# Rotary rotation by shifted partitions, projections a unit ahead, and reciprocals through small transfers in an attention and expert layer

### Which function is being tuned?

```python
h = (emb[x] @ W + b) * sqrt(512)
qkv = layernorm(h) @ W_qkv.T + b_qkv            # per head: q, k, v of 32
rot = concatenate([-x[..., 16:], x[..., :16]])  # of q and of k
x = x * cos + rot * sin
attn = softmax(where(causal, -10000, q @ k.T / sqrt(32)), over j)
h = h + (attn @ v) @ W_out.T + b_out
...                                             # expert layer on layernorm(h), added to h
```

### What does the change do?

The weights of queries and keys are laid out so that a partition holds (dimension, head) instead of (head, dimension). The two halves of a head are then the two halves of the partitions, and the rotation reads one product in TensorE's bank with shifted partitions; the second product with swapped weights, and these weights (`wr`), go. A projection's high part, its copy and its low part lie in one tile of three rows, and one transfer for each head moves all 96 partitions of the stack. Unit order is by sequence first. Two of the four projections are made a unit ahead, the stacks are double-buffered by unit, and the maxima are spread at other fractions. The reciprocal of the sums is taken on a gathered tile of 128 x 16, which then goes through DRAM and back, spread over the partitions. All values are copied by ScalarE, and the output projection begins earlier in the last unit.

```diff
-                for r in range(2):                       # phase A, GpSimd
-                    for j in range(2):
...
-                            pool.tensor_copy(dst[:, :, k * HF:(k + 1) * HF], src[:, :, (1 - k) * HF:(2 - k) * HF]
-                                             ).then_inc(wr_ok, 1)
...
-                    act.activation(wq[:, 0, j * D:(j + 1) * D], pw[j][:, :], ACT.Copy).then_inc(wqh_ok, 1)
+                    act.activation(folded(0, j), fold_of(j), ACT.Copy).then_inc(wqh_ok, 1)
...
-        BEATS = 4
+        BEATS = 5
...
-            for p, (start, split) in enumerate(((0.0, 0.1), (0.12, 0.22), (0.35, 0.45), (0.55, 0.65))):
-                out += [(start, ("proj", n + 1, p)), (split, ("split", n + 1, p))]
-                out += [(split + 0.02 * (h + 1), ("top", n + 1, (p, h))) for h in range(HPG)]
-            out += spread(n + 1, scores_of(1, 0), 0.42, 0.66) + spread(n + 1, scores_of(1, 1), 0.66, 0.88)
+            if n == 0:
+                ends, at = (0.40, 0.64, 0.88), ((0.0, 0.08), (0.06, 0.16), (0.25, 0.35), (0.42, 0.52))
+            else:
+                ends, at = (0.27, 0.54, 0.88), (None, None, (0.06, 0.16), (0.28, 0.38))
+                out += [(0.01, ("send", n + 1, p)) for p in range(2)]
...
+            if not last:
+                for p, (start, split) in enumerate(((0.60, 0.70), (0.74, 0.84))):
+                    out += [(start, ("proj", n + 2, p)), (split, ("split", n + 2, p))]
+            out += spread(n + 1, scores_of(1, 0), *ends[0:2]) + spread(n + 1, scores_of(1, 1), *ends[1:3])
...
-        every = [(b, g) for g in range(GROUPS) for b in range(BATCH)]
+        every = [(b, g) for b in range(BATCH) for g in range(GROUPS)]
...
-                    for i, w in enumerate((wq, wr)):      # TensorE
-                        free(("proj", n, p), i)
-                        products(pe, ring_bank(("proj", n, p), i)[:, :],
-                                 [(w[:, 0, cols], rs[:, 0, at]), (w[:, 0, cols], rs[:, 1, at]),
-                                  (w[:, 1, cols], rs[:, 0, at])]).then_inc(turned, 1)
+                    free(("proj", n, p))
+                    products(pe, ring_bank(("proj", n, p))[:, :],
+                             [(wq[:, 0, cols], rs[:, 0, at]), (wq[:, 0, cols], rs[:, 1, at]),
+                              (wq[:, 1, cols], rs[:, 0, at])]).then_inc(turned, 1)
...
-                        act.activation(hi[:, u, :], rc[:, u, :], ACT.Copy).then_inc(hi_ok, 1)
-                    elif kind == "top":
-                        act.activation(dst, rc[h * DK:(h + 1) * DK, p % 2, :], ACT.Copy).then_inc(top_ok, 1)
-                    elif kind == "value" and what >= V_DVE:
+                        for dst in (high, copy):
+                            act.activation(dst.bitcast(F32R), rows, ACT.Copy).then_inc(hi_ok, 1)
+                    elif kind == "value":
...
+                        act.activation(sums[:, o % 2, :], acc[1][:, :], ACT.Copy).then_inc(sum_out, 1)
...
-                            dve.tensor_tensor(dst[:, u, :], ring_bank((kind, n, p), i)[:, :],
-                                              cs[:, i, k * QB:(k + 1) * QB], ALU.mult).then_inc(rotated, 1)
+                        dve.tensor_tensor(rows, out[:, :], cs[:, 0, at], ALU.mult).then_inc(rotated, 1)
+                        for a in range(2):
+                            here, there = (slice(i * P // 2, (i + 1) * P // 2) for i in (a, 1 - a))
+                            dve.tensor_tensor(sines[there, :], out[here, :], cs[here, 1, at], ALU.mult
+                                              ).then_inc(rotated, 1)
...
-                        dve.reciprocal(sums[:, r * w:(r + 1) * w], sums[:, r * w:(r + 1) * w]).then_inc(rec_ok, 1)
+                    elif kind == "norm" and what[1] == "rec":
+                        dve.wait_ge(few_in, 16 * half_no(n, what[0]) + 16)
+                        dve.reciprocal(few[:, :], few[:, :]).then_inc(rec_ok, 1)
...
+                            sp.dma_start(dst.bitcast(F32), src[h:P:HPG, :, :]).then_inc(stacked[what][u], 16)
+                    elif kind == "norm":
...
+                            sp.dma_start(few[:, :], sums[0:P:DK, o % 2, :].rearrange("h (q c) -> h q c", q=DK)
+                                         ).then_inc(few_in, 16)
...
+                            sp.dma_start(t["recs"][o].rearrange("(p c) -> p c", p=P), few[:, :]).then_inc(rec_out, 16)
...
+                            sp.dma_start(sums[:, o % 2, :], src).then_inc(rec_in[o % 2], 16)
```

More of the change, by code:

```diff
@@ L50, in phase_a @@
 def phase_a(nc, t, keep):
-    ident, rt, rs, wq, wr, w2 = (keep[n] for n in ("ident", "rt", "rs", "wq", "wr", "w2"))
+    ident, rt, rs, wq, w2 = (keep[n] for n in ("ident", "rt", "rs", "wq", "w2"))
     with ExitStack() as ctx:
@@ L535, in phase_b @@
         e = [pair[:, 0, :, :], pair[:, 1, :, :], keep["e_room"]]
[L536 to L539, removed]
+        pvs = sb("pvs", [P, 2, QB], F32)
+        sums = sb("sums", [P, 2, QB], F32)
+        few = sb("few", [P, HPG * QB // P], F32)
+        rot = [keep["turned"], sb("rot", [P, 3, QB], F32)[:, :, :]]
         set_ = sem("set")
@@ L564, in phase_b @@
         sum_out = sem("sum_out")
+        few_in = sem("few_in")
         rec_ok = sem("rec_ok")
+        rec_out = sem("rec_out")
+        rec_in = [sem(f"rec_in{u}") for u in range(2)]
         norm = sem("norm")
@@ L572, in phase_b @@
         rt, w2 = keep["rt"][0:EMBX, :, :], keep["w2"]
-        wh, wl = ([q3t[:, 0, r, c, :] for c in range(DC)] for r in range(2))
+        wh, wl = ([rs[:, r, c * D:(c + 1) * D] for c in range(DC)] for r in range(2))
         order = [*range(TPB), *range(TPB + SPB, TILES), *range(TPB, TPB + SPB)]
@@ L660, in beside @@
         def beside(n):
-            out = spread(n, scores_of(0, 0), 0.02, 0.30) + [(0.36, ("maxima", n, 0))]
             if n + 1 == UNITS:
-                out += [(0.0, ("out_load", n, 0))] + [(0.12 + 0.06 * c, ("out_w", n, c)) for c in range(DC)]
+                out = [(0.01 + 0.02 * c, ("out_w", n, c)) for c in range(DC)]
                 for k, i in enumerate(range(-3, BEATS)):
                     own = beat(i)
-                    out += [(0.40 + 0.085 * (k + j / len(own)), step) for j, step in enumerate(own)]
+                    out += [(0.04 + 0.115 * (k + j / len(own)), step) for j, step in enumerate(own)]
@@ new lines, in beside @@
+            out = spread(n, scores_of(0, 0), 0.02, 0.27) + [(0.33, ("maxima", n, 0))]
+            if n == 0:
[3 more added lines that the diff above has]
+                out += [(0.01, ("send", n + 1, p)) for p in range(2)]
+            if last:
+                ends = (0.25, 0.50, 0.74)
+                out += spread(n + 1, scores_of(0, 0), 0.78, 0.94) + [(0.97, ("maxima", n + 1, 0))]
+                out += [(0.80, ("out_load", n, 0))]
@@ L676, in beside @@
+            out += [(ends[2] + 0.005, ("combine", n + 1, 0)), (ends[2] + 0.04, ("maxima", n + 1, 1))]
             return sorted(out, key=lambda step: step[0])
         def opening():
[L681 to L687, removed]
+            value = iter(range(TILES))
@@ L688, in opening @@
+            out = [("proj", 0, 0), ("proj", 0, 1), ("split", 0, 0), ("send", 0, 0)]
+            out += [("value", 0, next(value)) for _ in range(2)]
+            out += [("proj", 0, 2), ("split", 0, 1), ("send", 0, 1), ("proj", 0, 3)]
+            out += [("value", 0, next(value)) for _ in range(2)]
+            out += [("split", 0, 2), ("send", 0, 2)]
+            out += [("value", 0, next(value)) for _ in range(2)]
+            out += [("split", 0, 3), ("send", 0, 3)]
             out += [("value", 0, next(value)) for _ in range(2)]
@@ L694, in opening, with normalise, half_no @@
             return out + [("value", 0, v) for v in value]
[L696 to L701, removed]
+        def normalise(n, Q):
+            out = [[] for _ in range(16)]
+            for at, what in ((0, "gather"), (9, "rec"), (11, "spread"), (15, "scale")):
+                out[at].append(("norm", n, (Q, what)))
+            return out
+        def half_no(n, Q):
+            return n * NQ + turn(Q)
         def attend(n):
@@ L723, in attend @@
                             assert not parts
-                            parts = [("norm", behind[0], (blocks[behind[1]][0], r)) for r in range(RECS)]
+                            parts.extend(normalise(behind[0], blocks[behind[1]][0]))
                     if parts:
-                        out.append(parts.pop(0))
-            assert not ready and not parts
+                        out += parts.pop(0)
+            assert not ready
             if n + 1 == UNITS:
+                out += sum(parts, [])
                 for i in range(NB - 2, NB):
@@ L731, in attend @@
                 out.append(("w_load", n, 0))
-                parts = [("norm", n, (0, r)) for r in range(RECS)]
+                parts[:] = normalise(n, 0)
                 for i in range(BEATS, TILES + 1):
                     for step in beat(i):
```

(115 more changed lines are left out.)

128 lines of the change are left out of this document (54 added, 74 removed).

### What did one profiled run look like?

The page is one execution under the profiler, slowest core; times in us unless marked ns, Lnnn a source line. Parts: engine busy times, 40 slices in busy tenths (PEclk is TensorE's granted clock), DMA queues, the critical chain, the costliest instruction groups (busy, mean ns, idle before and its releaser), DMA issues.

```text
span 1220.4 us, 19756 instructions
## 1 busy us (share of the span) xinstructions
PE 1155.3 (95%) x6136; PEld 817.1 (67%) x6136; DVE 603.6 (49%) x1322; ACT 533.9 (44%) x969; POOL 380.0 (31%) x376
## 2 busy tenths in 40 slices
PE   5788999999999999998999999999999999999995
PEld 4554544444445445776788888888888888888883
DVE  4586777787777772554763464222332224222221
ACT  4357676676776765342212353222422224222221
POOL 7222333333333311211077113232232233232221
PEclk9899999999999999998999999999999999999998
DMA  5022121121211211422143668333353233333332
GB/s 166 18 70 53 27 62 35 36 52 40 49 45 27 62 45 44 173 105 78 53 143 84 212 220 276 57 57 67 76 138 66 53 57 66 53 61 62 53 61 27
DMA packets 53260, 95.38 MB, mean 78 GB/s; under 512 B 11080, under 2 KB 11336, under 8 KB 53016
## 3 DMA queue, kind: packets, MB, share of 16 engines
q1 hardware_dynamic: 36696, 60.78, 16.1%
q0 software_dynamic: 14144, 28.99, 13.3%
q10 hardware_dynamic: 2304, 4.20, 1.3%
HBM read 49.62 MB, written 27.37 MB: 63 GB/s over the span
## 4 chain that ended last, share of the span: by engine, by line
PE 51%; DVE 1%; DMA 0%; ACT 0%; issue 0%; POOL 0%; ACTq 0%; POOLq 0%; DVEq 0%
PE e_ps_g L46 16%; PE e_ps_u L46 15%; PE e_ps_y L46 15%; PE e_ps_h L1631 3%; PE e_ps_x L1594 2%; DMA out<-shared,e_pairs 0%; POOL out L1555 0%; DVE e_hs L1736 0%; ACT L1290 0%; DVE r_eqt L1317 0%; DVE r_gts L1319 0%; DVE r_eq L1316 0%; DVE r_gt L1315 0%; DVE r_rank L1320 0%; DVE e_xl L1708 0%
## 5 line engine op out<-in xcount | busy, mean ns | idle before, releaser
L1555 POOL DMA_INDIRECT out<-shared,e_pairs x54 | 86.8, 1608 | 336.9 <-ACT shared L1652 308.4
L46 PE MATMUL e_ps_g<-W,e_xh 128*128 (+1 forms) x560 | 180.9, 404 | 2.3 <-DVE e_xl L1708 2.3
L46 PE MATMUL e_ps_y<-W,e_hh 128*128 (+1 forms) x560 | 178.3, 399 | 1.8 <-DVE e_hl L1744 1.8
L46 PE MATMUL e_ps_u<-W,e_xh 128*128 (+1 forms) x560 | 172.5, 389 | 0.0
L1736 DVE TENSOR_TENSOR e_hs<-e_ps_u,e_sg 128x512 f32<-128x512 f32 x70 | 48.4, 691 | 230.9 <-PE e_ps_u L46 230.7
L938 PEld LDWEIGHTS b_sc_t<-W 97*128 97x128 f32 x384 | 69.0, 190 | 138.1 <-ACT b_e L1056 74.2
L938 PE MATMUL b_sc_t<-W 97*128 97x512 f32 (+3 forms) x384 | 146.6, 408 | 7.9 <-ACT b_e L1056 5.8
L1056 ACT ACTIVATE b_e<-b_sc_t 128x512 f32<-128x512 f32 (+3 forms) x256 | 120.1, 485 | 76.4 <-PE b_sc_t L938 73.6
L1121 DVE CUSTOM_DVE_ANT_0 b_ring<-b_ring,mask_q 128x128 f32<-128x128 f32 (+3 forms) x256 | 118.8, 516 | 34.1 <-PE b_ring L918 33.3
L46 PEld LDWEIGHTS e_ps_u<-W,e_xh 128*128 128x128 f32 x560 | 105.1, 188 | 22.0 <-issue 0.3
L918 PE MATMUL b_ring<-W 96*128 96x512 f32 (+3 forms) x384 | 114.2, 354 | 2.0 <-DVE b_mx L1118 0.9
(11 more groups left out here) (210 smaller groups left out, 1826.4 us busy)
## 6 DMA issues: line engine op xcount, KB each, us to landing
shared<-in_w SPq DMA_DIRECT2D x14, 1024.0 KB, 7.0
W<-W SPq DMA_DIRECT2D x128, 64.0 KB, 2.0
W<-b_lo SPq DMA_DIRECT2D x128, 64.0 KB, 2.0
out<-shared SPq DMA_DIRECT2D x32, 256.0 KB, 3.0
shared<-in_wg SPq DMA_DIRECT2D x7, 1024.0 KB, 8.3
xn<-shared SPq DMA_DIRECT2D x16, 256.0 KB, 2.1
shared<-out ACTq DMA_DIRECT2D x16, 256.0 KB, 3.2
shared<-in_qkv_w SPq DMA_DIRECT2D x12, 256.0 KB, 3.7
```

What stands on the lines that cost most here:

```text
L46: last = pe.matmul(out, l, r, start=(i == 0), stop=(i == len(terms) - 1))
L1555: pool.indirect_dma_start(out=t["out"], out_offset=bass.IndirectOffsetOnAxis(ap=pairs[:, a.at, 0:1], axis=0), in_=y[:, a.u, :], in_offset= ...
```

### How fast was the old version?

| | before |
|---|---|
| time, median of 3 (lowest to highest) | 1221.81 us (1216.71 to 1223.2) |
| profiled execution: time, span | 1222.47 us, 1220.4 us |
| busy over the span: TensorE, VectorE, ScalarE, GpSimd | 1155.3, 603.6, 533.9, 380.0 us |
| busy in the stretch from 150 to 200 us: TensorE, VectorE, ScalarE, GpSimd | 48.86, 39.34, 35.29, 18.66 us |
| granted TensorE clock in that stretch, share of full speed | 1.00 |

### What did the forecast say?

Hand-overs between in-order queues, with no engine full, were taken to set the attention pace. Savings of 28 us in seven units plus 3, 5 and 4 us elsewhere gave 40 us off 1222: 1181 us, between 1154 and 1208.

### Did it help?

The edit cost 5.5% of the run time.

The kernel after took 1288.07 us (median of 4, 1284.61 to 1291.42) against 1221.85 us before: a ratio of 1.055 with a 95% interval of 1.0508 to 1.0592. The profiled execution spans 1282.9 us instead of 1220.4 us. The expert stage, counted from its first matmul, is as long as it was (651.9 and 651.6 us); that matmul starts at 631.00 us instead of 568.72 us, so all of the difference, 62.3 us, lies ahead of it.

What follows compares the result with a forecast made beforehand.

Steps and rivals of the forecast that it cites:

- 4 us of a 49.8 us unit reach the end: Attention units: between TensorE's 2.7 us saving and about 6 us on ScalarE and VectorE, 4 us shorten each; seven give 28 us.
- The work per unit: Each attention unit: net about 6 us less on ScalarE, about 6.5 us less on VectorE, 2.7 us less on TensorE.
- ScalarE's 6 us less: Each attention unit: 16 copies of 0.625 us go, four full copies and two of sums come, net about 6 us less.
- TensorE's twelve matmuls less: Each attention unit: TensorE loses twelve matmuls; three follow three at 0.68 us, so 2.7 us less.
- VectorE's 6.5 us less: Each attention unit: 16 reciprocals and two copies go, four rotation multiplies of 0.686 us come, net about 6.5 us less.
- The reading of TensorE's waits: Attention stretch: transposed scores' weight load waited 68 us in total on the exponential's tile; less ScalarE and VectorE work shortens that.
- 3 us at the hand-over: Before the first projection: TensorE idled 3.98 us behind GpSimd's copies of rotated weights; these go, saving 3 us.
- 5 us in the opening: Opening: VectorE loses eight value copies of about 0.7 us and TensorE twelve matmuls, saving 5 us.
- 4 us in the last unit and its tail: Last unit: output projection starts earlier and its tail is shorter by one tile, saving 4 us.
- The way to the other side: Eight units: late landings in one in-order DMA queue stall scores and exponentials, 3 us more each, 1245 us; slower chance 0.06.

### Why was the prediction wrong?

**The main cause of the slowdown.** The change made TensorE stop once or twice in each attention unit for a transfer, and behind the longer of these stops its clock was half for 3 to 14 us. One stop came at the third projection, whose rotation waited for the room of a projection made a unit ahead, which its stack leaves only when the unit begins; the other at the masked value matmuls, behind a scaling that waited for the reciprocals' way through DRAM, in the same in-order queue as the stacks. With the third and fourth projections planned 0.10 of a unit later and the reciprocals taken on VectorE again, the kernel took 1237.9 us instead of 1288.1 us, and the second to sixth unit took 249.6 us instead of 282.1 us, against 246.9 us before the change. So 32.5 of the 35.2 us lost there are these two waits. Either edit alone gave 10.4 to 10.6 us in those units, since the other stop stayed, or grew. With both edits the expert layer still starts 18.8 us later in the profiled execution than before the change, and 12.4 us of that lie ahead of the second unit.

**"4 us of a 49.8 us unit reach the end"** (28 us in seven units). This is the step that failed. It counted the work that each engine loses and not when a buffer comes free. A middle unit went from 49.4 to 56.4 us, 7.0 us longer instead of 4 us shorter. The step's own mechanism, that work taken off VectorE and ScalarE shortens TensorE's waits, showed at most a smaller gain. With both stops closed and the reciprocals on VectorE, where ScalarE works 6.7 us less than before and VectorE 2.7 us more, a unit took 49.9 us. With the reciprocals left out altogether, where VectorE works 3.7 us less than before, it took 47.4 us, 2.0 us below before; but there the scaling also had no reciprocals to wait for.

**The work per unit.** ScalarE's 6 us less was right (174.2 to 141.7 us in five units, 6.5 us in one). TensorE's twelve matmuls less are there (1572 to 1512 in five units), but its busy time rose by 1.9 us a unit, at a granted clock of 0.90 instead of 0.99. VectorE's 6.5 us less was wrong: its busy time fell by 2.9 us a unit (193.1 to 178.7 us in five). The lengths of its instructions, added up, fell by 5.3 us a unit (47.2 to 41.9 us); small reciprocals of 0.5 us and a maximum that grew by 1.0 us, told below, were not in the forecast. The rest is overlap: VectorE's records overlapped by 8.6 us a unit before and by 6.1 us after, so taking instructions out saves less busy time than their lengths.

**The reading of TensorE's waits.** The 68.0 us for which the weight load of the transposed scores waited on the exponential were taken as room. In the kernel after this wait fell to 40.6 us while the kernel became slower. A weight load also stands idle while matmuls issued before it still run: in the same stretch before the change, the matmuls of these scores waited on the same exponential for only 5.2 us. So the weight load's wait is not time that TensorE can give back.

**"3 us at the hand-over, 5 us in the opening, 4 us in the last unit and its tail."** The first projection does start 2.25 us earlier, with 2.31 us of idle time ahead of it instead of 3.98 us. The opening after it is 5.6 us longer instead of 5 us shorter: in the trace the third projection's rotation stands 4.96 us and the fourth's 4.87 us for the stack of the projection two before, and TensorE has a hole of 7.83 us. The last unit and its tail are 9.0 us longer instead of 4 us shorter. Of that, the runs show the gather of the last sums, which queues behind 3 MB of expert weights: without the transfers the tail took 64.5 us instead of 70.6 us. The opening, the first unit (which carries six projections instead of four, 7.1 us longer), the seventh and the last unit were not taken apart by a run of their own.

**The way to the other side** was named rightly, a late landing behind the one in-order queue, but priced at 3 us a unit and given a chance of 0.06. The middle units lost 7.0 us each. What the price lacked was the clock: in the third unit TensorE was idle for 3.45 us, and its granted clock was 0.50 for some 10 us behind that. The Trainium skill, "TensorE: Matmul & The Clock Gate", section "What's actually happening", says that an idle array is gated to 1.2 GHz and a busy one runs at 2.4 GHz; the trace agrees, with a granted clock of 1.00 ahead of the hole and 0.50 behind it. One long hole is not needed for it: with no projection made a unit ahead TensorE's longest stop in a middle unit was 1.1 us, and the clock still fell to 0.50 in each, with a mean of 0.93. And what made the landing of the stack late was less the queue than the plan: the stack is sent when the unit starts, and its room is wanted 0.06 of a unit later.

### What carries over to other kernels?

Before work is moved ahead of its consumer, follow each buffer that it fills: when the work comes earlier but its outlet does not, the buffer is only held longer, and the next user of it waits. Where TensorE is nearly full, price a new wait by its hole and the stretch at half clock behind it, look at the clock even where only short stops are left, and look for a second wait hidden by the first before judging an edit by its time alone. A short transfer in place of compute costs little work but stands in a queue: ask what is issued right ahead of it, and which engine waits for it in order with other work behind.

### What did the runs show of the hardware?

The maximum over two small tiles on VectorE took 0.175 us in all its runs before, and 1.17 us in the median after. VectorE and then GpSimd in order of time in the kernel after:

```profile
258.25 1.18 DVE L1164 TENSOR_TENSOR b_mx<-b_mx 128x16 f32<-128x16 f32 x1
```

```profile
258.13 1.27 POOL L888 TENSOR_TENSOR b_rot<-b_rot 128x512 fp32r<-128x512 f32 x1 [0.68 <-ACT b_rot L1068]
```

It began while GpSimd's subtraction ran and ended at 259.43 us, 0.03 us after it. So it went in six of the eight units, with 0.68 to 1.20 us for the maximum. In the other two no GpSimd instruction ran beside it, and it took 0.175 us. The Trainium skill, "SBUF — State Buffer", section "SBUF: two separate sides", says that a VectorE operation with two SBUF inputs and a GpSimd operation that reads SBUF exclude each other for a whole instruction; these two rows agree. With no projection made a unit ahead no GpSimd instruction ran beside the maximum in any unit, and it took 0.174 to 0.176 us in all eight.

The second point is what a rotation with shifted partitions costs: a multiply of 64 partitions by 512 took 0.688 us, as much as one of 128 partitions (0.692 us), so two halves cost twice the whole.
